# Partition sums of a two-layer residual convolution: one full-array matmul in place of two half sums on 64x64 tiles

**Profiler page.** One profiled execution on the slowest core, in us unless ns is written; L12 is line 12 of the kernel. 1 busy time (PEld: TensorE's weight loads), 2 busy tenths in 40 slices (PEclk: granted clock), 3 DMA queues, 4 the chain that ended last, 5 costly groups with the idle time before them and its releaser, 6 DMA issues.

```text
span 1311.4 us, 41868 instructions
## 1 busy us (share of the span) xinstructions
PE 1267.1 (97%) x14848; PEld 723.0 (55%) x14848; DVE 1141.7 (87%) x1921; ACT 1142.6 (87%) x4644; POOL 1102.3 (84%) x1910
## 2 busy tenths in 40 slices
PE   3699999999999999999999999999999999999998
PEld 1255555555555555555555555555555555555655
DVE  6778999988899899899988889999988998988853
ACT  4679999999999999999999999999999999999740
POOL 1588988988988999898898998989989899988942
PEclk9899999999999999999999999999999999999999
DMA  9469999999999999999999999999999999998433
GB/s 373 149 226 329 324 314 330 323 332 330 328 318 316 330 331 328 332 328 312 331 324 323 328 332 317 323 329 321 331 332 329 317 325 331 327 329 304 178 149 149
DMA packets 123361, 402.67 MB, mean 307 GB/s; under 512 B 15120, under 2 KB 16656, under 8 KB 123152
## 3 DMA queue, kind: packets, MB, share of 16 engines
q1 hardware_dynamic: 123104, 399.99, 87.4%
q10 hardware_dynamic: 48, 0.01, 0.0%
HBM read 220.85 MB, written 176.16 MB: 303 GB/s over the span
## 4 chain that ended last, share of the span: by engine, by line
PE 92%; POOL 3%; DMA 2%; DVE 1%; issue 1%; SPq 0%; ACT 0%; DVEq 0%; POOLq 0%; ACTq 0%
PE conv L390 26%; PE conv L415 22%; PE conv L382 21%; PE conv L398 20%; POOL XN L644 3%; DMA X<-x 2%; PE sums L472 1%; DVE X L322 1%; PE sums L439 1%; PE sums L450 0%; SPq L178 0%; PE sums L432 0%; DVE ST L273 0%; PE sums L455 0%; PE sums L447 0%
## 5 line engine op out<-in xcount | busy, mean ns | idle before, releaser
L644 POOL TENSOR_SCALAR XN<-X,NEG,SCALE 128x336 f32<-128x336 f32 x1776 | 1078.1, 626 | 22.7 <-PE conv L398 22.3
L390 PE MATMUL conv<-XN,W 64*56 64x448 f32 x3072 | 741.9, 541 | 0.1
L415 PE MATMUL conv<-XN,W 64*57 64x448 f32 x3072 | 722.8, 543 | 11.5 <-POOL XN L644 6.2
L382 PE MATMUL conv<-XN,W 64*56 64x448 f32 x3072 | 720.2, 541 | 3.4 <-POOL XN L644 2.8
L398 PE MATMUL conv<-XN,W 64*56 64x432 f32 x3072 | 714.8, 527 | 0.0
L331 DVE TENSOR_TENSOR X<-conv,X 128x896 f32<-128x896 f32 x384 | 415.1, 1081 | 105.2 <-PE conv L398 101.2
L532 ACT ACTIVATE SKIP<-X 128x336 bf16<-128x336 f32 x1024 | 478.1, 471 | 0.0
L322 DVE TENSOR_TENSOR X<-conv,X 128x896 f32<-128x896 f32 (+1 forms) x512 | 424.0, 829 | 8.0 <-PE conv L415 8.0
L415 PEld LDWEIGHTS conv<-XN,W 64*57 64x57 f32 x3072 | 202.4, 128 | 157.9 <-issue 116.0
L273 DVE BATCH_NORM_STATS2 ST<-X 128x6 f32<-128x336 f32 x593 | 264.4, 490 | 26.9 <-DMA X<-x 26.8
L398 PEld LDWEIGHTS conv<-XN,W 64*56 64x56 f32 x3072 | 234.8, 127 | 92.3 <-issue 50.9
(11 more groups left out here) (40 smaller groups left out, 549.3 us busy)
## 6 DMA issues: line engine op xcount, KB each, us to landing
X<-x SPq DMA_DIRECT2D x384, 448.0 KB, 5.4
out<-X SPq DMA_DIRECT2D x384, 448.0 KB, 4.3
W<-w SPq DMA_DIRECT2D x32, 1008.0 KB, 8.7
W<-w SPq DMA_DIRECT2D x32, 354.0 KB, 6.7
GAIN<-X SPq DMA_DIRECT2D x64, 42.0 KB
W<-ROWS SPq DMA_DIRECT2D x124, 1.3 KB
W<-ROWS ACTq DMA_DIRECT2D x4, 1.3 KB
MARKS<-marks SPq DMA_DIRECT2D x1, 57.5 KB, 1.9
```

What stands on the lines that cost most here:

```text
L382: nc.tensor.matmul(conv1[q // 2 % 2][LIVE[s], q % 2, 0:N], W1[u // 2 % 2][PART[s], c, 1, :], normalised(1, u)[PART[s], c].rearrange("p b v ...
L390: nc.tensor.matmul(conv1[q // 2 % 2][LIVE[s], q % 2, 0:N], W1[u // 2 % 2][PART[1 - s], c, 2 - 2 * s, :], normalised(1, u)[PART[1 - s], c]. ...
L415: nc.tensor.matmul(conv0[WIDE[s], n % 3, 0:N], W0[u // 2 % 2][PART[s], c, 1:OUT + 1], normalised(0, u)[PART[s], c].rearrange("p b v -> p ( ...
L644: last = nc.gpsimd.tensor_scalar(normalised(l, u)[:, :, b, :], X[u % NX][:, :, b, :], negative_mean(l, u)[:, b:b + 1], SCALE[l][u % 2][:, ...
```

**Old kernel.**

- time, median of 3 runs: 1312.84 us (1312.19 to 1315.77)
- time of the profiled execution: 1313.22 us
- its span: 1311.4 us
- PE busy: 1267.1 us (97%), 14848 matmul records
- DVE, ACT, POOL busy: 1141.7, 1142.6, 1102.3 us
- share of the chain that ended last: PE 92%, POOL 3%, DMA 2%, DVE 1%
- records of the partition sums: 1792 matmul records on PE, 189 to 242 ns each in the mean

**Computes.**

```python
def _gn(v, G=32, eps=1e-5):
    g = v.reshape(B_, G, C_ // G, H_, W_)            # 12 channels in a group
    m = jnp.mean(g, axis=(2, 3, 4), keepdims=True)
    s = jnp.var(g, axis=(2, 3, 4), keepdims=True)
    return ((g - m) / jnp.sqrt(s + eps)).reshape(v.shape)

# layer 0: depthwise, circular over the 56 rows, one column wide
xp = _gn(x) + pe
x_cat = jnp.concatenate([xp, xp[:, :, :H - 1, :]], axis=2)
x = x + lax.conv_general_dilated(x_cat, weight, (1, 1), 'VALID', feature_group_count=C) + bias
# layer 1: depthwise 3x3, zero padding of 1
x = x + lax.conv_general_dilated(_gn(x), k, (1, 1), ((1, 1), (1, 1)), feature_group_count=C)
```

**Patch.** For each unit and layer the two half sums become one: the matrix `AVG` grows from 128x57 to 128x128 with its 56 columns of -1/224 standing twice, at 0 to 55 and at 64 to 119, and one matmul with all 128 partitions as its rows and all 128 as its output takes the place of four on 64x64 tiles. It stands where `begin_sums` stood; nothing stands behind `layer0` any more. For the gain term of layer 1, `GAIN_AVG` is widened in the same way and one matmul of 64 rows and 128 output columns replaces two of 64x57. The semaphores between the halves go away.

```diff
-        MARKS = sb("MARKS", [128, 2 * OUT + 1])
-        AVG, GAIN_AVG = (MARKS[:, k * OUT:(k + 1) * OUT] for k in range(2))
+        MARKS = sb("MARKS", [128, 2 * 128 + 1])
+        AVG, GAIN_AVG = (MARKS[:, k * 128:(k + 1) * 128] for k in range(2))
...
-            def begin_sums(l, u):
+            def add_sums(l, u):
                 pe.wait_ge(act_images, act_count[l, u])
                 sums_free((l, u))
                 if l == 0:
+                    first = stat_images(0, u)
                     pe.wait_ge(squares_done, u + 1)
-                    for s in range(2):
-                        nc.tensor.matmul(total0[WIDE[s]], AVG[PART[s]], ST0[u % 2][PART[s], :, 0], start=True, stop=False)
-                    for s in range(2):
-                        nc.tensor.matmul(total0[WIDE[s], stat_images(0, u):], AVG[PART[s]],
-                                         ST0[u % 2][PART[s], stat_images(0, u):, 1], start=False, stop=False
-                                         ).then_inc(sums_begun[s], 1)
+                    nc.tensor.matmul(total0, AVG, ST0[u % 2][:, :, 0], start=True, stop=False)
+                    nc.tensor.matmul(total0[:, first:], AVG, ST0[u % 2][:, first:, 1], start=False, stop=True
+                                     ).then_inc(sums_done[0], 2)
                 else:
                     pe.wait_ge(gain_summed, u + 1)
-                    nc.tensor.matmul(means[1][WIDE[0]], GAIN_AVG[PART[0]], negative_mean(0, u)[PART[0]], start=True, stop=True)
-                    for s in range(2):
-                        nc.tensor.matmul(total1[WIDE[s], :, 0], AVG[PART[s]], ST1[u % 2][PART[s]], start=True, stop=False
-                                         ).then_inc(sums_begun[s], 1)
-
-            def end_sums(l, u):
-                for s in range(2):
-                    pe.wait_ge(sums_begun[s], sums_place[l, u] + 1)
-                if l == 0:
-                    for s in range(2):
-                        nc.tensor.matmul(total0[WIDE[s]], AVG[PART[1 - s]], ST0[u % 2][PART[1 - s], :, 0],
-                                         start=False, stop=False)
-                    for s in range(2):
-                        nc.tensor.matmul(total0[WIDE[s], stat_images(0, u):], AVG[PART[1 - s]],
-                                         ST0[u % 2][PART[1 - s], stat_images(0, u):, 1], start=False, stop=True
-                                         ).then_inc(sums_done[0][s], 1)
-                else:
-                    for s in range(2):
-                        last = nc.tensor.matmul(total1[WIDE[s], :, 0], AVG[PART[1 - s]], ST1[u % 2][PART[1 - s]],
-                                                start=False, stop=True)
-                        if s == 1:
-                            last = nc.tensor.matmul(means[1][WIDE[1]], GAIN_AVG[PART[0]], negative_mean(0, u)[PART[0]],
-                                                    start=True, stop=True)
-                        last.then_inc(sums_done[1][s], 1)
+                    nc.tensor.matmul(means[1], GAIN_AVG[PART[0]], negative_mean(0, u)[PART[0]], start=True, stop=True
+                                     ).then_inc(sums_done[1], 1)
+                    nc.tensor.matmul(total1[:, :, 0], AVG, ST1[u % 2][:], start=True, stop=True).then_inc(sums_done[1], 1)
...
                     if i == 3 and exists(v + 1):
-                        begin_sums(0, v + 1)
+                        add_sums(0, v + 1)
...
                     if i == 9 and exists(v - 1):
-                        begin_sums(1, v - 1)
+                        add_sums(1, v - 1)
                     if 0 <= q - 1 < CHANNELS:
                         far_neighbours(q - 1)
                     if exists(v):
                         layer0(n)
-                    if i == 3 and exists(v + 1):
-                        end_sums(0, v + 1)
-                    if i == 9 and exists(v - 1):
-                        end_sums(1, v - 1)
```

More of the change, by code:

```diff
@@ L81, in residual_convs @@
         SHIFT = [[sb(f"SHIFT{l}_{k}", [128, ACT_NORM]) for k in range(2)] for l in range(2)]
-        MARKS = sb("MARKS", [128, 2 * OUT + 1])
-        AVG, GAIN_AVG = (MARKS[:, k * OUT:(k + 1) * OUT] for k in range(2))
-        TINY = MARKS[:, 2 * OUT:]
+        MARKS = sb("MARKS", [128, 2 * 128 + 1])
+        AVG, GAIN_AVG = (MARKS[:, k * 128:(k + 1) * 128] for k in range(2))
+        TINY = MARKS[:, 2 * 128:]
         SKIP = sb("SKIP", [128, 4, CG, V], mybir.dt.bfloat16)
@@ L107, in residual_convs @@
         gain_summed = sem("gain_summed")
-        sums_begun = [sem(f"sums_begun{s}") for s in range(2)]
-        sums_done = [[sem(f"sums{l}_done{s}") for s in range(2)] for l in range(2)]
+        sums_done = [sem(f"sums{l}_done") for l in range(2)]
         msq_ready = [sem(f"msq{l}_ready") for l in range(2)]
@@ L153, in residual_convs @@
         sums_before = dict(zip(sums_order[1:], sums_order))
-        sums_place = {lu: k for k, lu in enumerate(lu for lu in sums_order if lu[0] < 2)}
         act_order = [(l, u, b) for v in PHASES for l, u in ((1, v - 1), (0, v + 2))
@@ L267, in statistics @@
                         if u >= 2:
-                            for s in range(2):
-                                dve.wait_ge(sums_done[0][s], u - 1)
+                            dve.wait_ge(sums_done[0], 2 * (u - 1))
                             was = stat_images(0, u - 2)
@@ L522, in statistics @@
                         if u >= 2:
-                            for s in range(2):
-                                act.wait_ge(sums_done[l][s], u - 1)
+                            act.wait_ge(sums_done[l], 2 * (u - 1))
                     x = X[u % NX][:, :, b, :]
@@ L541, in mean @@
             def mean(l, u):
-                for s in range(2):
-                    act.wait_ge(sums_done[l][s], u + 1)
+                act.wait_ge(sums_done[l], 2 * (u + 1))
                 if l == 0 and u >= 3:
-                    for s in range(2):
-                        act.wait_ge(sums_done[1][s], u - 2)
+                    act.wait_ge(sums_done[1], 2 * (u - 2))
                 if l == 1 and u >= 2:
@@ L690 @@
     w1 = w1.reshape(NGROUP, 128, CG, 3, H)
-    marks = np.zeros((2, SIDE, 2 * OUT + 1), x.dtype)
-    marks[:, 0:H, 0:H] = -1.0 / (4 * H)
-    marks[0, 0:2 * CG, OUT:2 * OUT] = -1.0 / (4 * H * HALF)
-    marks[0, SIDE // 2, OUT:2 * OUT] = 1.0
-    marks[:, :, 2 * OUT] = EPS
-    marks[:, ONE, 2 * OUT] = 1.0
-    marks = marks.reshape(128, 2 * OUT + 1)
+    marks = np.zeros((2, SIDE, 2 * 128 + 1), x.dtype)
+    to = marks[:, :, 0:2 * 128].reshape(2, SIDE, 2, 2, SIDE)
+    to[:, 0:H, 0, :, 0:H] = -1.0 / (4 * H)
+    to[0, 0:2 * CG, 1, :, 0:H] = -1.0 / (4 * H * HALF)
+    to[0, SIDE // 2, 1, :, 0:H] = 1.0
+    marks[:, :, 0:2 * 128] = to.reshape(2, SIDE, 2 * 128)
+    marks[:, :, 2 * 128] = EPS
+    marks[:, ONE, 2 * 128] = 1.0
+    marks = marks.reshape(128, 2 * 128 + 1)
     nc = bacc.Bacc("TRN2", target_bir_lowering=False, num_devices=1, dynamic_dma_scratch_size=4096)
```

**Predicted.** The prediction took TensorE to bound the kernel: 0.38 us for emptying twice, less 0.02 for the second half, gives 0.36 us more per sum, times 128 is 46 us on about 1311 us. It predicted 1358 us, from 1322 to 1382 us.

**After the run.** The edit cost 3.7% of the run time.

| | before | after |
|---|---|---|
| median time | 1312.51 us | 1362.4 us (1361.26 to 1363.76) |
| ratio | | 1.0366, 95% interval 1.0344 to 1.0388 |
| span of the profiled execution | 1311.4 us | 1359.5 us |
| PE, DVE, ACT, POOL busy | 1267.1, 1141.7, 1142.6, 1102.3 us | 1316.9, 1142.0, 1138.6, 1096.1 us |

The change made the kernel 3.7% slower, by about 50 us (the median of before is that of one more run than ahead of the prediction). TensorE is the only engine whose busy time grew by more than 1 us, and it grew by 50 us, as much as the time.

A forecast was written before the change was run, and what follows sets the result against it.

The forecast's parts named there:

- That TensorE bounds the kernel: From 300 to 1200 us TensorE waits for other engines 0.4 us in all, so only holding up its convolution stream counts.
- That the array must empty on both ways: At each sum, going from 64x64 tiles to full size and back shows a pass's 0.19 us tail twice: 0.38 us.
- That four full passes take 0.18 us as the eight small ones did: In each sum, the four full-array passes kept in a row were put at the same 0.18 us as before.
- weights that can't be loaded ahead: At each sum, weights not loadable ahead would add some hundredths of a microsecond each.
- That removing the off-diagonal half wins almost nothing: In each sum, the removed off-diagonal second half costs almost nothing: 0.02 us less.
- Being ready earlier: Sums ready some 0.8 us earlier shorten ScalarE's 49.1 us of waiting, but TensorE doesn't wait for ScalarE: counted as nothing.

**Why the size was right, by two errors that cancel.**

**The cause.** A sum used to hold up TensorE's stream of convolution matmuls for about 0.2 us; as a full-array matmul it holds it up for 0.7 us in layer 0 and 0.8 us in layer 1. That is +0.52 and +0.65 us, 74 us for the 128 sums, of which 24 us are given back elsewhere, and 50 us (1312.5 to 1362.4 us) are left. The 0.7 us of a layer-0 sum are made of four parts in the trace. First, 0.09 us on the way in: the weights of a full-array matmul aren't loaded during the last convolution pass, their load starts 0.09 us behind that pass's last column, where on 64x64 tiles it was done by then. Second, 0.45 us for four passes one after the other, each with its own load of 128 columns, 0.11 us apart; with four passes more in the same place the kernel took 1419.5 us, 0.112 us per pass. Third, 0.11 us on the way out: the first convolution weights are loaded 0.56 us behind the first load of the sum, which is 0.11 more than the four passes. Fourth, 0.07 us that are left in the mean of the step; most of it is seen in the first two convolution passes on each tile, which are 0.41 to 0.42 us apart in place of 0.36 to 0.38. A single full-array matmul of 16 columns put into the kernel before, with nothing else changed, cost 40 us (1355.1 us against 1315.2). The layer-1 sum changes size once more, from 64 rows to 128; with that change alone taken out the kernel took 1355.6 us, 6 us less than the change as it was made.

**That TensorE bounds the kernel: right in the main, with a hole.** The forecast read that TensorE waits 0.4 us for other engines in 900 us, and it counted nothing for the others. That row counts only waits of matmuls. The waits of the weight loads stand under another engine name, and there the kernel before had these in the same stretch (columns: total, times, longest):

```profile
PEld conv L382 <- POOL XN L644: 7.7, 28, 0.6
...
PEld conv L382 <- DVE X L331: 6.2, 32, 0.2
...
PEld conv L415 <- POOL XN L644: 3.3, 15, 0.4
```

They name the engines, but their sums are not what the waits cost, as 0.2 us pass between two loads in this stream anyway. The cost is read from the times: the first centre matmul of a unit started 0.05 us behind the end of GpSimd's normalisation in 42 of 47 units, and in every second unit the centre matmul behind the layer-1 sum started 0.05 us behind the end of VectorE's add. So TensorE was not the only limit, and what the change adds to its stream doesn't all reach the end. This step of the forecast was wrong, by 24 us.

**That the array must empty on both ways: right, the size too high.** The forecast took the tail of a pass, 0.19 us, twice, 0.38 us. Measured are 0.09 us on the way in and about 0.11 us on the way out, 0.20 us in all; the single full-array matmul put into the kernel before gives the same, 0.42 us of which its two passes take 0.22. The Trainium skill (TensorEngine Tiling (Array Packing), Key Properties) states that changing the tiling mode drains TensorE; the traces agree in that nothing of the new size starts before the last pass of the old one is through with its columns, also for the change from 64x128 to 128x128, with about 0.1 us each time. That change inside the layer-1 sum the forecast didn't count.

**That four full passes take 0.18 us as the eight small ones did: wrong.** They take 0.45 us. On 64x64 tiles the loads are half as wide and loads for different tiles go on side by side: from the first of eight small passes to the first layer-0 convolution pass it is 0.18 us. On the full array there is one load after another. The forecast had only "some hundredths of a microsecond" per sum for weights that can't be loaded ahead, and left it out of its sum; the four passes took 0.27 us more. This term is the one that was most in error.

**That removing the off-diagonal half wins almost nothing: not shown by itself.** The forecast had 0.02 us; no run isolates it, and the measured +0.52 us holds it already.

**The sum.** The forecast had 0.36 us more per sum, 46 us and 1358 us. Measured were 0.52 and 0.65 us per sum, 74 us, and 24 us given back: 50 us and 1362.4 us. The two errors, 28 us too little for the sums and nothing for what is given back, are each several times the 4 us by which the time was missed. That the forecast came so close is luck.

**What was given back.** 8 us lie at the layer-1 sum: in every second unit of the kernel before its step was lengthened by 0.25 us by VectorE's late add, and after the change it is not. 16 us lie at the border between two layer-1 units, where the last and the first step together fell from 3.43 to 3.18 us. GpSimd's wait is a part of these: relieving GpSimd of one image of 14 in layer 1 made the kernel before 7 us faster (1309.9 against 1316.6 us, 0.9951, 0.9933 to 0.9969) and left the kernel after as it was (1361.5 us). A kernel that already waits there loses less when TensorE gets slower. With GpSimd out of the way, VectorE's add is next: in that kernel the first centre matmul followed the add by 0.145 us in all 47 units, and in 11 of them the add was late because VectorE had waited for x to arrive. These 11 account for 0.11 of the 0.19 us by which its border was still longer than the 3.18 us of after. No run takes VectorE or the transfers out of the way, so how the 16 us divide between the three stays open.

**Full array or one place.** The change did two things. With only the second half moved to the place of the first, on 64x64 tiles, the kernel took 1361.2 us (1.0355, 1.0331 to 1.038): the same loss with another cause, since the second half adds to what the first has written and waits for it, TensorE idle. The full-array matmul avoids this wait and pays the same in loads and changes of size. The kernel before escapes both, because between its two halves stand convolution matmuls that fill the time, and because all its matmuls have one tile size.

**Being ready earlier: no gain seen.** ScalarE's waiting for the sums, all lines together, fell only from 82.4 to 70.1 us. Whether the earlier sums helped GpSimd to get out of the way is not isolated. They weren't needed for it: in the kernel with the single full-array matmul added, where the second half of each sum stands where it stood before, the first centre matmul of a unit came 0.17 us or more behind GpSimd's end too.

**What to carry to other kernels.**

In a stream of matmuls on small tiles, a rare matmul of another tile size is priced by its entry and exit and by one unhidden weight load per pass, not by its columns: here 0.7 to 0.8 us for four passes of 16 to 48 columns. When small sums must be in such a stream, keep the tile size of the stream and put independent matmuls between two halves that depend on each other. To see whether TensorE is the only limit, read the waits of its weight loads as well as those of its matmuls, look whether a matmul starts at a fixed distance behind the end of another engine's work in unit after unit, take steps apart by unit before taking their mean, and expect a part of any added TensorE time to vanish into waits that are already there.

**What was not expected of the hardware.**

- Weights for a matmul of another tile size aren't loaded ahead: the first load came 0.09 us behind the last column of the pass before, where for the same tile size it started with that pass (607.90 for a use at 608.28).
- A change in the number of rows alone (64x128 to 128x128) costs as a change of size does, 0.1 us.
- Entering and leaving the full size together cost only about half of the two tails of 0.19 us that a pass shows: 0.09 and 0.11 us.
- The pitch of full-array passes of float32 was 0.112 us with 48, 27 and 16 columns alike.
